# Moving the pieces of three side streams to other places of the tile steps

## The chip, the cores and the metric

The kernel runs on one core of a Trainium2 chip. The metric is the device time of one execution in microseconds (us), the median of several runs.

## What is computed

For each of 32 images of 64 channels and 128 x 128 pixels the reference does three stages, each added to the one before. All of it is float32.

```
# 1. deformable sampling attention: 1024 queries an image, 8 heads, 8 points a head
q_feat  = bilinear_sample(feature_map, ref)
queries = q_feat @ W_q.T
h       = gelu(layer_norm(q_feat @ W_o1 + b_o1, ln_g, ln_b))
points  = ref + (h @ W_o2 + b_o2) * 4.0 * scale
sampled = bilinear_sample(feature_map, points)
keys, values = sampled @ W_k.T, sampled @ W_v.T
h0 = softmax(scores(queries, keys)) applied to values
# 2. linear attention: 4 heads of 32, 4 memory columns
h1 = h0 + rmsnorm(context(softmax(q), softmax(k), v) @ w_out + b_out) + layernorm(h0)
# 3. 16 experts of 128, the best two of them weighted
x2 = layernorm(h1); moe = sum over the top 2 of w_e * expert_e(x2)
out = h1 + layernorm(x2 + moe) * gamma + beta
```

## The kernel before

The 32 images are worked in 16 pairs (j = 0 and 1 in a pair). `body(i)` is one turn of the main loop, and there are 17. A body has 16 **tile steps** g = 0 to 15, one tile of 128 queries each; steps 0 to 7 work for image 0 of the pair, steps 8 to 15 for image 1. Each engine runs its own copy of `body` in its own program order, and engines meet through semaphores alone, so an instruction that waits holds up all that stands behind it on that engine.

In a step TensorE (PE) does, in order, these tile works: the transposes of the sampled corners (`sample_T`, line 458), the experts' first layer for half of them (`up(g, 0)`, line 603), the transposed output of the tile before (`output`, lines 629 and 630), four transposes of gated inputs (`inputs_T`, line 391, into `xt`), keys and values (`sample_kv`, line 476), the second layer (`down(g, 0)`, line 618), `up(g, 1)`, `inputs_T`, `down(g, 1)`. ScalarE (ACT) copies each result out of PSUM: `sampT`, `yT`, relu into `hid` (line 919), `moe`, `xgT`, `kv_sb`, relu, `xgT`. VectorE (DVE) makes the gated inputs `xg`, weighs the gathered corners of the next tile (`wbuf`), multiplies keys by the query and sums (`scores`), and every fourth step averages the values (`attend`). GpSimd (POOL) gathers corners from DRAM, some tiles ahead; SyncE loads images (`img`) and stores the corner maps.

Both `sample_kv` and `up` write the PSUM tile `hb`. `sample_kv` waits for the relu of `up(g, 0)`, and `up(g, 1)` waits for ACT's copy `kv_sb`. `down(g, 0)` waits for ACT's copy `moe` of the tile before.

Between the tile works stand **places**, where `next(...)` runs the next piece of a side stream on that engine:

- `attn`, the linear attention and the gate: six places a step on each engine (place 1 ahead of `up(g, 0)` or its relu, place 2 behind it, place 3 behind `output`, place 4 behind `sample_kv`, place 5 behind `up(g, 1)`, place 6 at the end). Image 1 of the pair before goes through steps 1 to 7, image 0 of this pair through steps 9 to 15. Attention has a chain of its own through all three engines, with one PSUM tile `cb`, filled and emptied 14 times.
- `side`: the corner map of the next pair (`chunk`, steps 0 to 7) at five places a, b, c, d, e of a step on PE and ACT (a ahead of place 1 of `attn`, b behind `output`, c behind place 4, d behind place 5, e at the end), and the query network of the next pair (`queries`, from step 8), on PE and ACT at the two places b and d, and on VectorE at two (A ahead of `attend`, B at the end).
- `fin`, the last layer norm (`finish`), from steps 0 and 8, at two places a step on ACT and VectorE.

A `yield` in a stream ends its piece, so n yields between two pieces put the second n places on; on VectorE `yield END` does it, and `yield from idle(n)` stands for n of them. On VectorE `step(...)` interleaves the pieces of several streams at a place, so that a piece whose next instruction needs its own last one gives way to another.

Of the kernel before, what the change touches and what calls it, by code (L numbers as in the profile page):

```python
# [19 lines left out]
TILES = NQ // 128  # L20
# [22 lines left out]
def build(nc, x, interp, ref, ident, headmask, descend, wqT, wkT, wvT, wo1, bo1, lng, lnb, wo2, bo2,  # L43
# [3 lines left out]
    with ctx:  # L47
# [339 lines left out]
        def _(pe):  # L387
# [32 lines left out]
            def queries(n):  # L420
                u = XA_USES - 5

                for t0, nt in QO:
# [17 lines left out]
                yield  # L441
# [38 lines left out]
            def idle(n):  # L480
                for _ in range(n):
                    yield
# [4 lines left out]
            def attention(i, j):  # L487
# [16 lines left out]
                yield  # L504
# [12 lines left out]
                yield  # L517

                for u in range(2):
# [7 lines left out]
                    yield from idle(2)  # L527
# [7 lines left out]
                yield  # L535
# [9 lines left out]
                yield  # L545
# [4 lines left out]
                yield  # L550
# [13 lines left out]
                yield  # L564
# [7 lines left out]
                yield from idle(6)  # L572
# [59 lines left out]
            def body(i, first=False, second=False, maps=True, last=False):  # L632
                for g in range(S2):
# [15 lines left out]
                    if g < TILES:  # L649
                        next(side, None)  # L650
# [18 lines left out]
                    if g < TILES:  # L669
                        next(side, None)  # L670
# [9 lines left out]
                    if g < TILES:  # L680
                        next(side, None)
# [23 lines left out]
        def _(act):  # L705
# [40 lines left out]
            def queries(n, par):  # L746
                u = XA_USES - 5

                if past(n, S2, -S2):
                    act.wait_ge(k_used, n * S2 - S2)  # L750

                for t0, nt in QO:
# [12 lines left out]
                yield  # L765
# [3 lines left out]
                yield  # L769
# [4 lines left out]
                yield  # L774
# [3 lines left out]
                yield  # L778
# [34 lines left out]
            def attention(i, j):  # L813
# [3 lines left out]
                yield  # L817
# [3 lines left out]
                yield  # L821
# [11 lines left out]
                yield  # L833
# [10 lines left out]
                yield  # L844

                for u in range(2):
# [5 lines left out]
                    yield  # L852
# [3 lines left out]
                    yield  # L856
# [3 lines left out]
                yield from idle(4)  # L860
# [3 lines left out]
                yield  # L864
# [3 lines left out]
                yield  # L868
# [5 lines left out]
                yield from idle(3)  # L874
# [17 lines left out]
                yield  # L892
# [3 lines left out]
                yield  # L896
# [8 lines left out]
                yield from idle(3)  # L905
# [28 lines left out]
            def finish(i, j):  # L934
                yield
                yield
# [3 lines left out]
                yield  # L940
# [4 lines left out]
            def body(i, par, first=False, second=False, maps=True, last=False):  # L945
                for g in range(S2):
# [21 lines left out]
                    if g < TILES:  # L968
                        next(side, None)
# [19 lines left out]
                    if g < TILES:  # L989
                        next(side, None)  # L990
# [8 lines left out]
                    if g < TILES:  # L999
                        next(side, None)  # L1000
# [26 lines left out]
        def _(dve):  # L1027
# [42 lines left out]
            def queries(n, par):  # L1070
                yield END
                yield END
# [4 lines left out]
                yield END  # L1077
# [398 lines left out]
```

## Time and profile before

| | |
|---|---|
| runs | 3676.38, 3686.06, 3691.97 us; median 3686.06 us |
| profiled execution, own time | 3682.74 us |
| its span | 3680.9 us |
| one body with all streams | 211.4 to 215.4 us |
| instructions | 90047 |

The profile names for each instruction its engine, line, duration and the idle time of its engine just before it, with what ended that idle time. Most instructions of ACT and VectorE are issued by helpers, so that lines 715 (copy), 718 (square), 741 to 744 (seed of a reciprocal root) and 1051 (tensor-tensor) recur; the names of the tiles tell which is meant. A row on a stretch gives its start and end, its length, then the busy time and number of instructions of PE, of PE's weight loads, of DVE (VectorE), ACT and POOL, then the granted TensorE clock as a share of full speed, the busy share of the DMA engines, and GB/s.

### The profile page before, as it was taken

How to read it: one execution, taken by the hardware profiler on the slowest of the kernel's cores; microseconds unless marked ns; L12 is line 12 of the kernel's file. 1: busy time of each engine (PE TensorE's matmuls, PEld its weight loads, DVE VectorE, ACT ScalarE, POOL GpSimd, SP SyncE). 2: the span in 40 equal slices, each digit the busy share in tenths (PEclk: the TensorE clock that was granted, in tenths of full speed). 3: DMA queues.
4: the chain of work that ended last, by engine and by line, in shares of the span. 5: the costliest groups of instructions: out<-in, count | busy, mean ns of one | idle time of the engine just before them, and what ended most of it. 6: DMA issues, size and time to landing. Idle time of an engine off the chain costs nothing.

```text
span 3680.9 us, 90047 instructions
## 1 busy us (share of the span) xinstructions
PE 3183.1 (86%) x36896; PEld 2752.9 (75%) x36896; DVE 2797.9 (76%) x4768; ACT 2127.1 (58%) x4401; POOL 2253.4 (61%) x2052
## 2 busy tenths in 40 slices
PE   2475989989898988989899898989899898998887
PEld 1355878778787877878787787878778787877776
DVE  1148788887878878787887878788787878878863
ACT  1233656656565665657566665756566575655554
POOL 0177777666665757666675766667576666757700
PEclk9977999999999999999999999999999999999999
DMA  4694956748394764839376583938567393843300
GB/s 147 213 328 128 288 165 216 232 143 275 100 306 128 227 214 151 269 103 309 121 232 207 166 261 116 305 114 255 178 186 241 123 302 110 262 149 97 89 4 7
DMA packets 681990, 686.98 MB, mean 187 GB/s; under 512 B 76156, under 2 KB 599408, under 8 KB 665072
## 3 DMA queue, kind: packets, MB, share of 16 engines
q1 hardware_dynamic: 583280, 412.66, 36.6%
q0 software_dynamic: 98304, 268.57, 22.7%
q8 instruction: 296, 4.85, 0.5%
q14 instruction: 110, 0.90, 0.1%
HBM read 406.34 MB, written 274.73 MB: 185 GB/s over the span
## 4 chain that ended last, share of the span: by engine, by line
PE 50%; DVE 24%; ACT 11%; DMA 5%; issue 4%; SPq 3%; POOL 3%; DVEq 0%; POOLq 0%; ACTq 0%
PE hb L603 10%; PE yb L618 9%; PE st L458 6%; ACT hid L919 5%; DVE kv_sb L1051 5%; DMA img<-x_dram 5%; PE xa L391 5%; PE hb L476 4%; DVE wbuf L1051 4%; PE cb L391 3%; POOL gath L368 3%; PE xt L391 2%; PE xa L413 2%; DVE xg L1051 2%; PE cb L539 2%
## 5 line engine op out<-in xcount | busy, mean ns | idle before, releaser
L368 POOL DMA_INDIRECT gath<-corner_map,idx x2048 | 2253.2, 1100 | 1235.8 <-issue 614.9
L1051 DVE TENSOR_TENSOR wbuf<-gath,w 128x1024 f32<-128x1024 f32 x512 | 617.1, 1221 | 162.2 <-PE st L458 97.0
L919 ACT ACTIVATE hid<-hb 128x1024 f32<-128x1024 f32 x512 | 524.9, 1025 | 323.5 <-PE hb L603 313.8
L603 PE MATMUL hb<-xgT,w 64*128 64x128 f32 x8192 | 619.1, 293 | 101.6 <-ACT kv_sb L715 101.6
L603 PEld LDWEIGHTS hb<-xgT,w 64*128 64x128 f32 x8192 | 533.2, 196 | 199.7 <-issue 198.2
L618 PE MATMUL yb<-hid,w 128*64 128x128 f32 x8192 | 578.5, 283 | 92.9 <-ACT hid L919 44.8
L618 PEld LDWEIGHTS yb<-hid,w 128*64 128x64 f32 x8192 | 453.5, 139 | 179.5 <-ACT hid L919 102.3
L458 PE MATMUL st<-id_sb,wbuf 128*128 128x128 f32 x3328 | 433.2, 282 | 21.5 <-DVE wbuf L1051 21.5
L391 PE MATMUL xa<-id_sb,img 128*128 128x128 f32 x2048 | 351.2, 298 | 112.5 <-DVE outb L1401 58.6
L715 ACT ACTIVATE rows<-xa 128x512 f32<-128x512 f32 x512 | 306.7, 599 | 209.6 <-PE xa L391 208.2
L458 PEld LDWEIGHTS st<-id_sb,wbuf 128*128 128x128 f32 x3328 | 371.3, 144 | 51.9 <-issue 26.3
L391 PEld LDWEIGHTS xa<-id_sb,img 128*128 128x128 f32 x2048 | 246.0, 153 | 170.4 <-issue 84.3
L1051 DVE TENSOR_TENSOR xg<-gates,x 128x512 f32<-128x512 f32 x512 | 340.2, 687 | 33.4 <-PE xt L391 31.2
L715 ACT ACTIVATE sampT<-st 128x512 f32<-128x512 f32 x256 | 152.3, 595 | 362.3 <-PE st L458 362.3
L391 PE MATMUL xt<-id_sb,xg 128*128 128x128 f32 x2048 | 328.0, 285 | 2.0 <-DVE xg L1051 2.0
L476 PE MATMUL hb<-wkv,sampT 64*128 64x128 f32 x4096 | 319.0, 299 | 9.7 <-ACT sampT L715 6.4
L476 PEld LDWEIGHTS hb<-wkv,sampT 64*128 64x128 f32 x4096 | 268.8, 200 | 57.1 <-issue 50.1
L715 ACT ACTIVATE xgT<-xt 128x512 f32<-128x512 f32 x512 | 307.2, 600 | 6.0 <-PE xt L391 6.0
L715 ACT ACTIVATE kv_sb<-hb 128x1024 f32<-128x1024 f32 x256 | 261.6, 1022 | 81.3 <-PE hb L476 80.9
L391 PEld LDWEIGHTS xt<-id_sb,xg 128*128 128x128 f32 x2048 | 249.8, 149 | 18.4 <-issue 6.1
L1051 DVE TENSOR_TENSOR kv_sb<-kv_sb,q_sb 128x512 f32<-128x512 f32 x256 | 176.8, 691 | 18.6 <-ACT kv_sb L715 18.1
L1146 DVE TENSOR_REDUCE sc<-kv_sb 128x64 f32<-128x512 f32 x256 | 175.3, 685 | 4.5
(192 smaller groups left out, 4131.6 us busy)
## 6 DMA issues: line engine op xcount, KB each, us to landing
corner_map<-rows SPq DMA_DIRECT2D x224, 1024.0 KB
img<-x_dram SPq DMA_DIRECT2D x128, 1024.0 KB
gath<-corner_map,idx POOLq DMA_INDIRECT x2048
corner_map<-rows SPq DMA_DIRECT2D x32, 960.0 KB
out_dram<-outb SPq DMA_DIRECT2D x32, 256.0 KB, 3.6
interp_sb<-interp_dram SPq DMA_DIRECT2D x1, 1024.0 KB
w<-w_dram SPq DMA_DIRECT2D x1, 512.0 KB
w<-w_dram SPq DMA_DIRECT2D x2, 252.0 KB
```

The costliest lines, as they stand in the source:

```text
L368: pool.indirect_dma_start(gath[s][:, p, :], None, corner_maps[par].rearrange("y x c -> (y x) c"), bass.IndirectOffsetOnAxis(idx[par][:, g, ...
L391: return nc.tensor.transpose(dst, src, id_sb[:, :])
L413: last = mm(xa[j * C:(j + 1) * C, q * QR:(q + 1) * QR], rows[k % 2][:, j, 1 + y0 + r, :], interp_sb[:, (2 * qy + r) * QR:(2 * qy + r + 1) ...
L458: last = mm(st[:, (2 * h + q) * 128:(2 * h + q + 1) * 128], wbuf[h][:, k, 2 * q:2 * q + 2, :].rearrange("p s c -> p (s c)"), id_sb[:, :], ...
L476: last = mm(hb[:, b * 512 + q * 128:b * 512 + (q + 1) * 128], sampT[g % 2][half, q * 128:(q + 1) * 128], wkv[half, :], start=True, stop=True)
L539: mm(cb[:, 0:HID + 1], ek[:, t, :], va[:, t, :], start=(t == 0), stop=False)
L603: last = mm(hb[:, a * 512 + n * F:a * 512 + (n + 1) * F], w1[half, 4 * h + n, :], xgT[half, 4 * h + n, :], start=True, stop=True)
L618: last = mm(yb[a * C:(a + 1) * C, 0:128], w2[:, e * C:(e + 1) * C], hid[:, a, n, :], start=(h == 0 and n == 0), stop=(h == 1 and n == 3))
L715: return nc.scalar.activation(dst, src, ACT.Copy)
L919: nc.scalar.activation(hid[:, :, :, :].rearrange("p a n f -> p (a n f)"), hb[:, :], ACT.Relu).then_inc(h_relu, 1)
L1051: return V.tensor_tensor(out_, a, b, op)
L1146: V.reduce_sum(sc[:, g % 4, :, :].rearrange("p s h -> p (s h)"), kv_sb[:, 0, :].rearrange("p (n d) -> p n d", d=DH), AX).then_inc(scored, 1)
```

## The change

Pieces of the three streams stand at other places. No computation, semaphore or buffer is changed. In a body's numbering (attention of image 1 in steps 1 to 7; for image 0 add 8 to the step), written step.place:

| engine | piece | before | after |
|---|---|---|---|
| ACT | square of the centred input | 1.2 | 1.1 |
| VectorE | its row sum (line 1187) | 1.2 | 1.1 |
| VectorE | normalising, `xn` | 1.3 | 1.2 |
| VectorE | divide the softmaxed queries (`qn_ready`) | 3.1 | 2.6 |
| ACT | copy `qnT` | 3.3 | 3.2 |
| PE | product with `wout` (lines 548, 549) | 4.2 | 4.3 |
| ACT | copy `ms` | 4.2 | 4.1 |
| ACT | square and copy of the attention's output | 4.3 | 4.4 |
| VectorE | `xln` plus input | 4.2 | 4.3 |
| VectorE | row sum of the third norm (line 1239) | 5.3 | 5.1 |
| VectorE | top two, then gates | 6.3, 6.5 | 6.4, 6.6 |
| PE / ACT | transpose of the gates / its copy | 7.2 / 7.2 | 7.3 / 7.4 |

The query network gets all five places a to e on PE and ACT. PE's three products (line 427) go from 8b, 8d, 9b to 8a, 8d, 9c; the transposes of `os_` stay at 11b and the last product (line 445) goes from 11d to 11c. ACT's copies of them go from 8b, 8d, 9b to 8b, 8e, 9c; its square goes from 9d to 9e, the seed from 10b into the same piece at 9e, the exponential stays at 10d, the copy `hT` stays at 11b, the last copy goes from 11d to 11c. VectorE's last piece, the four weight products `w4`, goes from 12A to 13B. In `finish` the sum `outb` goes on VectorE from 8A to 8B, ACT's square from 9A to 8B (its seed stays at 9B), the scaling by the root from 9B to 10A and the last two additions from 10A to 11A; for the other image 8 steps earlier.

```diff
@@ PE, queries, attention, body
                     last.then_inc(xa_filled, 1)
+                    yield from idle((3, 4, 9)[u - XA_USES + 5])
                     u += 1
-                    yield
-                yield
-                yield
-                yield
...
                 transpose(cb[:, 0:128], cmT[:, :]).then_inc(cb_filled, 1)
-                yield
+                yield from idle(2)
...
                 mm(cb[:, 0:2 * C], id_sb[:, :], bout[:, :], start=False, stop=True).then_inc(cb_filled, 1)
-                yield
...
-                yield from idle(6)
+                yield from idle(7)
...
-                    if g < TILES:
-                        next(side, None)
+                    next(side, None)
@@ ACT, queries
+                yield from idle(1)
                 if past(n, S2, -S2):
                     act.wait_ge(k_used, n * S2 - S2)
...
+                    yield from idle((3, 3, 2)[u - XA_USES + 5])
                     u += 1
-                    yield
...
                 square(os_[:, :, :], oc[:, :, :], float(O1) ** -0.5).then_inc(o1_sq, 1)
-                yield
 
                 act.wait_ge(o1_dev, n + 1)
                 rsqrt_seed(st16[:, 1, :], st16[:, 2, :], st16[:, 3, :], st16[:, 4, :], 1.0, eps_sb[:, 0:1]).then_inc(o1_seed, 1)
-                yield
+                yield from idle(4)
@@ ACT, attention
                 banks = cb[:, :].rearrange("p (a r) -> p a r", a=2)
-                yield
 
                 act.wait_ge(cen_ready, n2 + 1)
                 square(sq[:, :, :], cen[:, :, :]).then_inc(sq_done, 1)
-                yield
+                yield from idle(2)
...
-                yield from idle(4)
+                yield from idle(5)
 
                 act.wait_ge(cb_filled, f0 + 9)
                 nc.scalar.activation(cm[:, :], cb[:, 0:128], ACT.Copy, scale=float(HD) ** -0.5).then_inc(cb_emptied, 1)
-                yield
 
                 act.wait_ge(cb_filled, f0 + 10)
                 copy(ms[:, :], cb[:, 0:2 * C]).then_inc(cb_emptied, 1)
-                yield
+                yield from idle(3)
...
-                yield from idle(3)
+                yield from idle(2)
@@ VectorE, attention
                 yield from centre(hj, cen[:, :, :], st8[:, 12, :], C, cen_ready)
-                yield END
 
                 dve.wait_ge(sq_done, n2 + 1)
...
-                yield END
+                yield from idle(1)
...
-                yield from idle(5)
+                yield from idle(6)
...
                 tt(qs[:, :, :], qs[:, :, :], bc(qst[:, 0, :], HD), ALU.subtract).then_inc(qmax_done, 1)
-                yield from idle(3)
+                yield from idle(2)
...
                 yield from centre(h1j, cen[:, :, :], st8[:, 12, :], C, cen_ready)
-                yield from idle(2)
 
                 dve.wait_ge(sq_done, n2 + 2)
                 V.reduce_sum(st8[:, 8, :], sq[:, :, :], AX).then_inc(dev_ready, 1)
-                yield from idle(2)
+                yield from idle(4)
```

## Rows read from the trace of the kernel before

**Rows 1.** The page's busy times, with shares of the span.

```profile
PE 3183.1 (86%) x36896; PEld 2752.9 (75%) x36896; DVE 2797.9 (76%) x4768; ACT 2127.1 (58%) x4401; POOL 2253.4 (61%) x2052
```

**Rows 2.** Busy time in stretches, here steps 1, 9, 11, 13, 15 of body 8.

```profile
1870.28:1886.41 16.13, 13.68 (x164) 12.29 (x161) 12.57 (x25) 10.38 (x25) 12.47 (x13) 0.89 0.92 290
...
1976.59:1990.91 14.32, 11.34 (x118) 9.99 (x117) 12.95 (x25) 8.00 (x19) 9.71 (x12) 0.88 0.33 95
...
2003.31:2023.77 20.46, 16.17 (x150) 14.02 (x149) 13.82 (x21) 8.84 (x15) 4.27 (x4) 0.83 0.34 130
...
2036.32:2049.83 13.51, 9.12 (x110) 7.69 (x108) 12.36 (x23) 6.64 (x17) 10.50 (x10) 1.00 0.34 99
...
2060.85:2070.79 9.94, 9.11 (x112) 7.75 (x110) 9.63 (x17) 5.10 (x9) 7.73 (x8) 1.00 0.32 95
```

**Rows 3.** Sums over bodies 2 to 14: steps 1, then 9, 11, 13.

```profile
sum 210.56, PE 178.72 PEld 160.65 DVE 163.34 ACT 135.52 POOL 163.04; mean PE 13.75 PEld 12.36 DVE 12.56 ACT 10.42 POOL 12.54
...
sum 193.18, PE 154.48 PEld 134.55 DVE 170.09 ACT 109.73 POOL 131.93; mean PE 11.88 PEld 10.35 DVE 13.08 ACT 8.44 POOL 10.15
...
sum 271.16, PE 215.92 PEld 187.10 DVE 179.11 ACT 115.02 POOL 56.00; mean PE 16.61 PEld 14.39 DVE 13.78 ACT 8.85 POOL 4.31
...
sum 182.13, PE 127.69 PEld 108.38 DVE 167.14 ACT 88.99 POOL 141.46; mean PE 9.82 PEld 8.34 DVE 12.86 ACT 6.85 POOL 10.88
```

**Rows 4.** Timeline of step 9, body 8: start, duration, instruction, idle before.

```profile
1986.36 2.08 PE L603 MATMUL hb<-xgT,w 64*128 64x128 f32 x16 [2.98 <-ACT kv_sb L715]
...
1979.69 1.02 ACT L919 ACTIVATE hid<-hb 128x1024 f32<-128x1024 f32 x1 [0.34 <-PE hb L603]
...
1984.01 0.21 ACT L741 ACTIVATE st<-st 128x16 f32<-128x16 f32 x1 [2.05 <-DVE st L1189]
...
1985.20 1.01 ACT L715 ACTIVATE kv_sb<-hb 128x1024 f32<-128x1024 f32 x1
...
1980.11 0.69 DVE L1063 SCALAR_TENSOR_TENSOR cen<-st,h 128x512 f32<-128x512 f32 x1
...
1981.89 0.67 DVE L1187 TENSOR_REDUCE st<-qs 128x8 f32<-128x512 f32 x1
...
1983.81 0.17 DVE L1189 SCALAR_TENSOR_TENSOR st<-st 128x8 f32<-128x8 f32 x1
```

**Rows 5.** Timeline of step 11, body 8.

```profile
2008.65 0.44 PE L391 MATMUL xa<-id_sb,os_ 128*128 128x128 f32 x2 [0.83 <-DVE os_ L1051]
2012.51 1.97 PE L391 MATMUL cb<-id_sb,qs 128*128 128x128 f32 x8 [3.42 <-DVE qs L1051]
...
2019.54 0.17 DVE L1218 RECIPROCAL rs<-cb 128x1 f32<-128x1 f32 x1 [4.82 <-PE cb L540]
```

**Rows 6.** Timeline of step 13, body 8.

```profile
2038.22 1.16 PE L603 MATMUL hb<-xgT,w 64*128 64x128 f32 x16
2040.65 0.43 PE L629 MATMUL yb<-b2bd,gT 128*128 128x64 f32 x2 [1.27 <-ACT yT L715]
...
2044.98 1.09 PE L618 MATMUL yb<-hid,w 128*64 128x128 f32 x16 [2.13 <-ACT moe L715]
...
2039.16 0.21 ACT L741 ACTIVATE st<-st 128x8 f32<-128x8 f32 x1 [3.43 <-DVE st L1228]
...
2044.10 0.63 ACT L718 ACTIVATE qs<-cen 128x512 f32<-128x512 f32 x1 [2.58 <-DVE cen L1063]
```

**Rows 7.** Timeline of step 12, body 8: ACT's copy `ms`.

```profile
2027.90 0.27 ACT L715 ACTIVATE ms<-cb 128x128 f32<-128x128 f32 x1
```

**Rows 8.** Granted clock in a stretch of step 9 (columns as in Rows 2).

```profile
1986.30:1988.50 2.20, 2.14 (x17) 1.95 (x18) 2.13 (x5) 0.46 (x2) 1.59 (x3) 0.50 0.35 106
```

**Rows 9.** Waits in total: us, times, longest.

```profile
POOL gath L368 <- DVE idx L1051: 407.4, 16, 160.2
...
POOL gath L368 <- DVE wbuf L1051: 213.6, 74, 6.6
...
PE xa L391 <- DMA img<-x_dram: 24.8, 26, 2.7
```

More of the change, by code:

```diff
@@ L516, in attention @@
                 mm(cb[0:33, 0:128], d33[:, :], id_sb[:, :], start=True, stop=True).then_inc(cb_filled, 1)
-                yield
+                yield from idle(1)
                 for u in range(2):
@@ L526, in attention @@
                     last.then_inc(cb_filled, 1)
-                    yield from idle(2)
+                    yield from idle((2, 2)[u])
                 pe.wait_ge(qn_ready, i * 2 + j + 1)
@@ L534, in attention @@
                 last.then_inc(cb_filled, 1)
-                yield
+                yield from idle(1)
                 pe.wait_ge(cb_emptied, f0 + 7)
@@ L563, in attention @@
                 last.then_inc(cb_filled, 1)
-                yield
+                yield from idle(1)
                 pe.wait_ge(cb_emptied, f0 + 12)
@@ L668, in body @@
                         down(i - 1, g, 0)
-                    if g < TILES:
-                        next(side, None)
+                    next(side, None)
                     if not first:
@@ L679, in body @@
                     next(attn, None)
-                    if g < TILES:
-                        next(side, None)
+                    next(side, None)
                     if g % TILES == TILES - 1:
@@ L747, in queries @@
                 u = XA_USES - 5
+                yield from idle(1)
                 if past(n, S2, -S2):
@@ L832, in attention @@
                 copy(ek[:, :, :].rearrange("p t c -> p (t c)"), cb[:, :]).then_inc(cb_emptied, 1)
-                yield
+                yield from idle(1)
                 act.wait_ge(cb_filled, f0 + 3)
@@ L843, in attention @@
                 copy(wqkv[C:C + 1, 2, :], cb[32:33, 0:128]).then_inc(cb_emptied, 1)
-                yield
+                yield from idle(1)
                 for u in range(2):
@@ L851, in attention @@
                          four[:, :, :, 1, :]).then_inc(cb_emptied, 1)
-                    yield
+                    yield from idle((1, 1)[u])
                     if u == 0:
@@ L904, in attention @@
                 nc.scalar.activation(tk[:, 5, :], tk[:, 4, :], ACT.Exp).then_inc(top_exp, 1)
-                yield from idle(3)
+                yield from idle(5)
                 act.wait_ge(cb_filled, f0 + 14)
@@ L967, in body @@
                         outputs_T(*done)
-                    if g < TILES:
-                        next(side, None)
+                    next(side, None)
                     if g % 4 == 0:
@@ L988, in body @@
                     next(attn, None)
-                    if g < TILES:
-                        next(side, None)
+                    next(side, None)
                     if not first:
@@ L998, in body @@
                     next(attn, None)
-                    if g < TILES:
-                        next(side, None)
+                    next(side, None)
                     if g % TILES == TILES - 1:
@@ L1070, in queries @@
             def queries(n, par):
-                yield END
-                yield END
+                yield from idle(2)
                 dve.wait_ge(xa_emptied, n * XA_USES + XA_USES - 2)
@@ L1090, in queries @@
                 tt(os_[:, :, :], os_[:, :, :], oc[:, :, :], ALU.mult).then_inc(gelu_in, 1)
-                yield END
+                yield from idle(1)
                 dve.wait_ge(gelu_exp, n + 1)
@@ L1272, in attention @@
                 dve.wait_ge(gates_ready, i * 2 + j + 1)
-                yield END
-                yield END
+                yield from idle(5)
             def gate_inputs(i, g):
@@ L1292, in finish @@
             def finish(i, j):
+                yield from idle(1)
                 dve.wait_ge(y_taken, i * S2 + TILES * (j + 1))
```

52 lines of the change are left out of this document (20 added, 32 removed).

## The prediction, made before the changed kernel was built or run

> **What bounds the kernel.** I read the page's busy times first: TensorE is busy for 86% of the span, VectorE for 76%, so no engine is full and the order of waits decides [rows 1]. Then I cut a late body into its steps with the view of busy time in stretches. The reader is to see that steps with the same tile work differ: step 15, which has hardly any side piece on TensorE, takes 9.94 us with 0.83 us of it idle, while step 11 takes 20.46 us with TensorE busy for 16.17 [rows 2]. Over the 13 bodies from 2 to 14, steps 1, 9, 11 and 13 take 16.20, 14.86, 20.86 and 14.01 us in the mean (210.56, 193.18, 271.16 and 182.13 by 13) [rows 3]. These four are where a placement can win. The timeline of each says why TensorE stood.
>
> Step 9: TensorE waits 2.98 us for ACT's copy `kv_sb` ahead of the second `up`. ACT was late since it stood 2.05 us ahead of a seed (line 741), and that waited for VectorE's small operation of line 1189, the last of a row-sum piece that VectorE ran in place 2, mixed with the weighing [rows 4]. Step 1 is the same chain for the other image. Step 11: TensorE waits 0.83 us for the gelu's result and then 3.42 us for the divided queries, both VectorE's; afterwards VectorE waits 4.82 us for TensorE's context. The two engines wait for each other in turn [rows 5]. Step 13: ACT stands 3.43 us at the start of the step for a row sum, so `sampT` and `yT` are late and TensorE waits 1.27 us; then ACT stands 2.58 us for the centred input ahead of the copy `moe`, and TensorE waits 2.13 us ahead of `down` [rows 6].
>
> The wait is not all: after the 2.98 us of step 9 the granted clock is 0.50, that is 1.2 GHz, and 16 matmuls of `up` take 2.08 us [rows 4, 8]; sixteen such at the head of step 13 take 1.16 us [rows 6]. After step 13's waits in body 8 the clock stays at 1.00 [rows 2]; in steps 1, 9 and 11 the mean over the step is 0.89, 0.88 and 0.83 [rows 2].
>
> **The change, part by part.** I replay each step with the durations of its own rows; times are from the step's start.
>
> *Step 9* starts at 1976.59. VectorE's centring ends at 4.2 (1980.80) [rows 4], and nothing ahead of it moves in sum: `outb`, 0.8 us, goes from 8A to 8B, both before it. ACT now has its square ahead of the first relu, so it squares at 4.25 to 4.9, and the relu that ran from 3.1 [rows 4] runs from 4.9 to 5.9. `sample_kv` needs that relu and would have come at about 4.1 (the product of 9b is gone from ahead of it): a new wait of 1.85 us. On VectorE the row sum follows the square at once: 0.67 us and two small ones, so the seed can start at 6.0 instead of 7.4 [rows 4]. Seed 0.85, `xgT` 0.6, `kv_sb` 1.0: copied at 8.5 instead of 9.6 [rows 4]. TensorE does `sample_kv` to 7.1, `down` to 8.2, the query product (9c) to 8.85 and goes on into `up` with no wait. The rest (1.16, 0.6, 0.6, 1.1) ends at 12.3. Against 14.86: **-2.6 us**. The waits are one of 1.85 in place of one of 2.98, and I take the clock as staying up, between the 2.13 us that did not lower it in step 13 [rows 2, 6] and the 2.45 us that did in step 1.
>
> *Step 1* in the same way: relu to 5.3, `kv_sb` copied at 8.4 instead of 10.0, `xn` ready at 10.4 as before, so TensorE now waits 0.7 us there; the step ends at 14.1 against 16.20, -2.1. But steps 1 to 7 run with a DMA share of 0.9 to 1.06, 0.92 in step 1 [rows 2], and TensorE already waits for `img` there in some bodies, 24.8 us in 26 waits [rows 9]. A shorter step 1 gives the same bytes less time. The give-back lies between 0 and 2.1; I take 1.3. **-0.8 us**.
>
> *Step 10*: ACT has the query network's seed at the end of step 9 (0.85 us, after VectorE's sum), so `sampT` and the copy `ek` behind it are late and TensorE waits some 0.3 us more: **+0.3 us**.
>
> *Step 11*: VectorE no longer waits for the finish's seed (its scaling stands at 10A, not 9B), the two last additions of `finish` (1.4 us) now stand behind the divided queries, and the division stands in place 6 of step 10, mixed with the gelu piece, ahead of the gated inputs (0.68 us each). Adding the pieces up in order, the divided queries are ready at 7.3 in place of 9.1, the gelu at 6.1 in place of 5.3. TensorE waits 1.6 and 0.8 in place of 0.83 and 3.42 [rows 5]: -1.8 us. If the clock stays up in that stretch another 1.6 us go; 2.4 us of waiting broken once by 0.4 us of work is so near both cases above that I take half: **-2.5 us**, bounds -1.8 and -3.4. Behind it VectorE reaches the context division just when TensorE has it, instead of waiting 4.82 us [rows 5], and the last query product, now at 11c, lets the index piece run early. So VectorE enters step 12 about 2 us earlier against TensorE.
>
> *Step 12* (and 4): ACT's `ms` now stands with `cm` ahead of the relu, but TensorE fills it only behind `output`. ACT stands there, in body 8 from 3.2 to 4.5; the copy that ended at 2028.17 [rows 7], 4.4 from the start, ends at 4.9, and 16 matmuls wait for it. **+0.5 us** in step 12, **+0.3** in step 4, where a chunk covers part. Bounds 0 and +1.3, what ACT stands there.
>
> *Step 13*: the four weight products and what goes with them (1.9 us of VectorE) leave step 12 for 13B, and with the 2 us above and TensorE's half more in step 12 the row sum that ended 2.8 into step 13 ends before it starts. The seed is then done at 0.4, `sampT` is not late, the centred input is ready at 4.3 instead of 7.8, and `moe` is copied at 5.2, ahead of `down`. Both waits [rows 6] go. The step comes to 10.4, step 15's 9.94 [rows 2] and a little for two pieces: **-3.6 us** against 14.01.
>
> *At nothing*: `qnT` a place early (ACT waits for TensorE's transposes, but the next copy that TensorE needs, `moe`, is a microsecond ahead of its use); the third norm's row sum at 5.1 and 13.1 (VectorE stands 0.7 to 1.7 us for the square, and the weighing behind it is due only a step later); top two and gates a place later (ready 1.9 into step 15, their transpose comes at 3.7); w4 (due in step 15). Their cover is VectorE's and ACT's slack in those steps; with it gone each costs its own 0.7 to 2 us.
>
> Sum for a body: -2.6 - 0.8 + 0.3 - 2.5 + 0.5 + 0.3 - 3.6 = -8.4 us. Fifteen bodies (1 to 15) have all of these steps with expert work: -126 us. The profiled execution took 3682.7 us, its span 3680.9; 3682.7 - 126 = 3557, and the median shown lies 3 us above the profiled one: **3558 us**. A measurement of this kernel can tell about 0.5% from no change, 18 us.
>
> Two rules of the Trainium skill bear on this, and the sum rests on neither. "TensorE: Matmul & The Clock Gate" (Part 1) says that the array's clock is at half rate by default and is released by sustained activity; the 1.2 GHz stretch agrees [rows 8], and by it more broken-up waits, as in the new step 11, need not spare the clock. "SBUF — State Buffer" (Reading the diagram) says that VectorE with two SBUF inputs and a GpSimd operation that reads SBUF lock each other out of a shared port pair; that speaks against packing VectorE more tightly beside the gathers.
>
> **The rivals.**
> B, the stalls of steps 9, 1 and 11 only move: ACT and VectorE now pass one chain (centring, square, row sum, seed, normalising) to and fro within two places, and each handover waits for whatever is in front. For it: the new 1.85 and 1.6 us waits of my own replay. Against it: the 4.82 us that VectorE has to give [rows 5]. Then only step 13 pays: -3.6 + 1.1 - 0.8 = -3.3 a body, 3682.7 - 50 + 3 = 3636 us.
> C, nothing comes back: step 1 keeps its 2.1, step 11 gets 3.4, steps 4, 10 and 12 cost nothing. -2.6 - 2.1 - 3.4 - 3.6 = -11.7, times 15 is -176: 3510 us. For it: ACT is busy for 58% only [rows 1]. Against: the DMA share.
> D, the moved pieces lie beside other work and change nothing: 3686 us. Against it: four of the moves touch exactly the instructions that end the waits [rows 4 to 6].
> E, slower: the square ahead of the relu (places 9.1 and 1.1). ACT waits there for VectorE with the relu behind it, and TensorE waits for the relu at `sample_kv`. If VectorE comes to the centring later than in [rows 4], each microsecond costs TensorE one, twice a body. It would have to be 4.8 us late to turn -8.4 into +1.2 a body, where slower begins; 5 us late gives 3683 - 126 + 150 + 3 = 3710 us. For it: `outb` and the average stand just ahead. Against: they are the same work as before.
> F, the gathers: VectorE is more densely busy, each gather instruction (1100 ns in the mean, 2253.2 us in 2048) gets longer, and POOL becomes the bound. It waits 407.4 and 213.6 us for VectorE's indices and free slots [rows 9], so 621 us, or 0.3 us for each gather, have to go first; 0.35 us each, 717 in all, would give 3686 + 96 = 3782 us. This is the port rule above; the trace speaks against it, since POOL runs ahead by tiles in steps where VectorE is busy for 12.36 of 13.51 us [rows 2].
>
> **How the numbers follow.** Forecast 0.57, B 0.17, C 0.12, D 0.05, E 0.06, F 0.03. The first three are faster: 0.86; D is the same: 0.05; E and F slower: 0.09. The range goes from C, a little below since the first and last bodies may gain too, to just above B: 3500 to 3650. D, E and F, 0.14, stay outside.
>
> **What would show it.** In a late body: step 13 near 10.4 us with ACT at its seed at once; step 9 near 12.3 with one wait of about 1.9 ahead of `sample_kv` and none ahead of the second `up`; step 11 near 18.4 with waits of 1.6 and 0.8 and the context's reader not waiting; steps 4 and 12 longer by under 1 us; waits for `img` up by about 1.3 a body. The prediction is wrong if VectorE is late at the centring of step 9, if the clock falls where I have it up, or if the waits for `img` take back more than step 1 gives.

## The result: 3494 us, outside the range

The changed kernel takes 3494.1 us in the median (3491.3 to 3498.1, 4 runs), the kernel before, on the same chip, 3681.2 us (3675.8 to 3692.0, 4 runs). The ratio is 0.9486, 95% interval 0.9460 to 0.9512: faster by 187 us where I had forecast 128 us. The direction and the places were right; the time lies 6 us below the low end of the range.

The page of the changed kernel: TensorE's busy share is 89% where it was 86 [rows 1], with the same instructions.

```profile
PE 3103.2 (89%) x36896; PEld 2676.2 (77%) x36896; DVE 2794.5 (80%) x4768; ACT 2122.0 (61%) x4401; POOL 2345.8 (67%) x2052
```

Sums over bodies 2 to 14 of the changed kernel, steps 1, 9, 11 and 13, the answer to [rows 3]. Divided by 13 these are 12.92, 11.46, 17.41 and 9.94 us.

```profile
sum 167.97, PE 159.47 PEld 141.82 DVE 149.87 ACT 132.92 POOL 135.55; mean PE 12.27 PEld 10.91 DVE 11.53 ACT 10.22 POOL 10.43
...
sum 149.00, PE 132.95 PEld 112.65 DVE 137.24 ACT 106.81 POOL 99.83; mean PE 10.23 PEld 8.67 DVE 10.56 ACT 8.22 POOL 7.68
...
sum 226.30, PE 199.05 PEld 170.07 DVE 204.35 ACT 117.47 POOL 90.94; mean PE 15.31 PEld 13.08 DVE 15.72 ACT 9.04 POOL 7.00
...
sum 129.28, PE 117.70 PEld 100.01 DVE 116.89 ACT 83.94 POOL 103.61; mean PE 9.05 PEld 7.69 DVE 8.99 ACT 6.46 POOL 7.97
```

Means of all steps that moved, worked out in the same way, in us; the others agree within 0.02:

| step | before | after | difference | forecast |
|---|---|---|---|---|
| 1 | 16.20 | 12.92 | -3.28 | -2.1 |
| 4 | 13.77 | 13.97 | +0.20 | +0.3 |
| 6 and 7 | 25.50 | 26.91 | +1.41 | +1.3 |
| 8 | 9.95 | 10.16 | +0.21 | 0 |
| 9 | 14.86 | 11.46 | -3.40 | -2.6 |
| 10 | 12.50 | 12.35 | -0.15 | +0.3 |
| 11 | 20.86 | 17.41 | -3.45 | -2.5 |
| 12 | 12.55 | 12.72 | +0.17 | +0.5 |
| 13 | 14.01 | 9.94 | -4.07 | -3.6 |
| sum | | | -12.4 | -8.4 |

Fifteen times -12.36 is -185 us. The two profiled executions behind the table differ by 191 us, and the other 6 were gained before body 2: its step 1 starts 18.5 us earlier (571.18 instead of 589.65), where body 1 alone would give 12.4. So the table holds all but those 6 us.

Step 9 of body 8 (it starts at 1881.69), changed kernel, timeline; the answer to [rows 4], with VectorE's sum `outb` at its new place as the first VectorE line. The relu waits for the square, `sample_kv` for the relu (1.12 us, 1.85 forecast), and nothing is left ahead of the second `up`. VectorE stands 0.70 us for the square.

```profile
1886.99 1.16 PE L473 MATMUL hb<-wkv,sampT 64*128 64x128 f32 x16 [1.12 <-ACT hid L910]
1889.84 1.16 PE L599 MATMUL hb<-xgT,w 64*128 64x128 f32 x16
...
1885.30 0.63 ACT L711 ACTIVATE qs<-cen 128x512 f32<-128x512 f32 x1 [0.59 <-DVE cen L1050]
1885.84 1.00 ACT L910 ACTIVATE hid<-hb 128x1024 f32<-128x1024 f32 x1
...
1882.11 0.67 DVE L1038 TENSOR_TENSOR outb<-x,moe 128x504 f32<-128x504 f32 x1
...
1884.58 0.68 DVE L1050 SCALAR_TENSOR_TENSOR cen<-st,h 128x512 f32<-128x512 f32 x1
1885.96 0.69 DVE L1171 TENSOR_REDUCE st<-qs 128x8 f32<-128x512 f32 x1 [0.70 <-ACT qs L711]
```

Step 11 of body 8 (starts at 1905.50), the answer to [rows 5]: waits of 0.85 and 0.69 us, and VectorE's wait for the context is down from 4.82 to 1.87.

```profile
1910.86 0.44 PE L391 MATMUL xa<-id_sb,os_ 128*128 128x128 f32 x2 [0.85 <-DVE os_ L1038]
1911.99 1.77 PE L391 MATMUL cb<-id_sb,qs 128*128 128x128 f32 x8 [0.69 <-DVE qs L1038]
...
1918.65 0.17 DVE L1202 RECIPROCAL rs<-cb 128x1 f32<-128x1 f32 x1 [1.87 <-PE cb L537]
```

Step 13 of body 8 (starts at 1936.24), the answer to [rows 6]: the square has no wait, `moe` is copied at 4.8 instead of 8.5, and `down` follows `sample_kv` at once. Below them is step 12's `ms`, the answer to [rows 7]: ACT stands 1.05 us for it.

```profile
1941.61 1.09 PE L614 MATMUL yb<-hid,w 128*64 128x128 f32 x16
...
1940.27 0.62 ACT L711 ACTIVATE qs<-cen 128x512 f32<-128x512 f32 x1
1940.79 0.21 ACT L708 ACTIVATE moe<-yb 128x64 f32<-128x64 f32 x1
...
1927.82 0.28 ACT L708 ACTIVATE ms<-cb 128x128 f32<-128x128 f32 x1 [1.05 <-PE cb L546]
```

### The profile page after: what moved, and what is told of

Same layout as the page of the kernel before. It is cut to its first block, busy times and chain, and to the rows that moved or that the text cites. A ratio compares the mean times of both kernels' runs of the same rounds, so it can differ in the third digit from the quotient of the medians.

```text
span 3489.5 us, 90046 instructions
## 1 busy us (share of the span) xinstructions
PE 3103.2 (89%) x36896; PEld 2676.2 (77%) x36896; DVE 2794.5 (80%) x4768; ACT 2122.0 (61%) x4401; POOL 2345.8 (67%) x2052
## 4 chain that ended last, share of the span: by engine, by line
PE 52%; DVE 20%; ACT 11%; DMA 6%; issue 4%; POOL 4%; SPq 4%; DVEq 0%; POOLq 0%; ACTq 0%
PE hb L599 10%; PE yb L614 9%; PE st L455 7%; ACT hid L910 6%; DMA img<-x_dram 5%; PE hb L473 5%; PE xa L391 5%; DVE wbuf L1038 4%; POOL gath L368 4%; DVE kv_sb L1038 3%; PE xa L413 2%; PE xt L391 2%; PE cb L391 2%; PE cb L536 2%; PE cb L550 2%
## 5 line engine op out<-in xcount | busy, mean ns | idle before, releaser
L368 POOL DMA_INDIRECT gath<-corner_map,idx x2048 | 2345.5, 1145 | 967.9 <-issue 618.5
L614 PE MATMUL yb<-hid,w 128*64 128x128 f32 x8192 | 566.8, 279 | 69.8 <-ACT hid L910 51.5
L599 PE MATMUL hb<-xgT,w 64*128 64x128 f32 x8192 | 591.4, 284 | 15.5 <-ACT kv_sb L708 13.3
L599 PEld LDWEIGHTS hb<-xgT,w 64*128 64x128 f32 x8192 | 507.7, 188 | 111.2 <-issue 108.0
L614 PEld LDWEIGHTS yb<-hid,w 128*64 128x64 f32 x8192 | 443.5, 137 | 154.8 <-ACT hid L910 115.7
L455 PEld LDWEIGHTS st<-id_sb,wbuf 128*128 128x128 f32 x3328 | 369.2, 143 | 52.0 <-issue 26.9
L473 PE MATMUL hb<-wkv,sampT 64*128 64x128 f32 x4096 | 312.0, 294 | 36.2 <-ACT hid L910 27.4
L391 PE MATMUL xt<-id_sb,xg 128*128 128x128 f32 x2048 | 319.4, 279 | 0.3 <-DVE xg L1038 0.3
L391 PEld LDWEIGHTS xt<-id_sb,xg 128*128 128x128 f32 x2048 | 239.4, 145 | 18.0 <-issue 5.9
```

Source lines behind the costliest of these rows:

```text
L368: pool.indirect_dma_start(gath[s][:, p, :], None, corner_maps[par].rearrange("y x c -> (y x) c"), bass.IndirectOffsetOnAxis(idx[par][:, g, ...
L391: return nc.tensor.transpose(dst, src, id_sb[:, :])
L455: last = mm(st[:, (2 * h + q) * 128:(2 * h + q + 1) * 128], wbuf[h][:, k, 2 * q:2 * q + 2, :].rearrange("p s c -> p (s c)"), id_sb[:, :], ...
L473: last = mm(hb[:, b * 512 + q * 128:b * 512 + (q + 1) * 128], sampT[g % 2][half, q * 128:(q + 1) * 128], wkv[half, :], start=True, stop=True)
L599: last = mm(hb[:, a * 512 + n * F:a * 512 + (n + 1) * F], w1[half, 4 * h + n, :], xgT[half, 4 * h + n, :], start=True, stop=True)
L614: last = mm(yb[a * C:(a + 1) * C, 0:128], w2[:, e * C:(e + 1) * C], hid[:, a, n, :], start=(h == 0 and n == 0), stop=(h == 1 and n == 3))
```

## The experiments

Each kernel is named by the one thing that it has otherwise. Its times stand beside runs of the kernel before on the same chip; means of steps are those of bodies 2 to 14 of its profiled execution. One body is worth 15 times its difference in the total. The waits for images in steps 6 and 7 vary: the two steps together took 25.6 to 27.9 us in the kernels below that leave the image loads alone, and 26.9 in the changed kernel. So a part's effect is read from its own step, and a total can stray from it by 15 times such a difference.

### The opening of attention: alone, and undone

```diff
 (on the kernel before)
@@ ACT: attention
-                yield
                 act.wait_ge(cen_ready, n2 + 1)
                 square(sq[:, :, :], cen[:, :, :]).then_inc(sq_done, 1)
-                yield
+                yield from idle(2)
@@ VectorE: attention
                 yield from centre(hj, cen[:, :, :], st8[:, 12, :], C, cen_ready)
-                yield END
...
-                yield from idle(5)
+                yield from idle(6)
```

> The kernel before with the opening of attention alone at its new places: ACT's square at 1.1 and 9.1, VectorE's row sum behind its centring there, the normalising at 1.2 and 9.2. Theory (VectorE is the second bound in steps 9 to 11): steps 1 and 9 get shorter by some 3.3 us each as in the changed kernel, but TensorE gains 3 us on VectorE and VectorE only 1, so about 2.4 us come back as a longer wait for the divided queries in step 11; with 1.4 us back at the image waits, a body gets 2.5 to 3 us shorter: 3640 us. Rival (the terms of my sum are independent of each other): steps 1 and 9 pay in full and step 11 stays at 20.9: 5.3 us a body, 3602 us.

Measured: 3605.0 us (3599.0 to 3608.3), ratio 0.9785 (0.9751 to 0.9820). Sums of steps 1, 9 and 11:

```profile
sum 171.00, PE 159.50 PEld 141.86 DVE 159.26 ACT 132.72 POOL 134.54; mean PE 12.27 PEld 10.91 DVE 12.25 ACT 10.21 POOL 10.35
...
sum 154.32, PE 131.11 PEld 113.44 DVE 142.07 ACT 89.40 POOL 97.99; mean PE 10.09 PEld 8.73 DVE 10.93 ACT 6.88 POOL 7.54
...
sum 269.24, PE 213.49 PEld 184.66 DVE 179.61 ACT 115.01 POOL 75.78; mean PE 16.42 PEld 14.20 DVE 13.82 ACT 8.85 POOL 5.83
```

Steps 1 and 9 are 13.15 and 11.87 us, 3.05 and 2.99 shorter, and step 11 stays at 20.71. The rival holds: the gain was not passed on to step 11. Two smaller pieces came back: 0.6 us in step 10, which grew to 13.08 us, where TensorE waits for a small VectorE result (`d33`), and another 0.6 us in steps 2 to 8, most of it at the images of step 6.

Undone in the changed kernel, the same edit the other way round:

> The changed kernel with the opening alone put back: square and row sum at 1.2 and 9.2, normalising at 1.3 and 9.3. Theory (VectorE second bound): steps 1 and 9 go back to about 16.2 and 14.9, but step 11 loses its two waits (1.56 us and the slow clock), so 3.9 us a body more: 3553 us. Rival (independent terms): 5.3 us a body more, step 11 unchanged at 17.4: 3574 us.

Measured: 3541.6 us (3538.2 to 3550.8), ratio 0.9622 (0.9586 to 0.9659). Neither: step 1 goes back by 2.68 to 15.60 us, but step 9 by 1.55 alone, to 13.01, and step 11 stays at 17.20. With the other parts in place the opening is worth half as much in step 9 as alone, since the wait that it removes has become shorter by their work: TensorE waits 1.97 us for `kv_sb` in all 13 bodies, where it was 2.98, and the step runs at the full clock in 8 of them. Both runs speak against my theory that step 11 answers to step 9.

### The division of the queries undone

```diff
                 tt(qs[:, :, :], qs[:, :, :], bc(qst[:, 0, :], HD), ALU.subtract).then_inc(qmax_done, 1)
-                yield from idle(2)
+                yield from idle(3)
...
                 tt(qs[:, :, :], qs[:, :, :], bc(qst[:, 2, :], HD), ALU.mult).then_inc(qn_ready, 1)
-                yield from idle(5)
+                yield from idle(4)
```

> The changed kernel with VectorE's division of the softmaxed queries back at 3.1 and 11.1, behind the first gated inputs. Theory (its place is what shortened step 11): ready at 8.3 in step 11 in place of 6.4, so TensorE waits about 3.1 us there in place of 1.56, and step 11 grows by 1.6 to 2.8 us with the clock; nothing in step 3: 3518 to 3536 us. Rival (step 11 was shortened by what VectorE no longer waits for or does ahead of it, finish and seeds): step 11 changes by under 0.5 us, 3494 to 3502 us.

Measured: 3518.6 us (3516.2 to 3524.7), ratio 0.9555 (0.9530 to 0.9580). Step 11 has 19.96 us, +2.56, as the theory has it. The total grew by only 25 us, since steps 6 and 7 are 0.9 us a body shorter in the profiled execution. In step 11 of body 8 (timeline) the gelu is no longer late and the divided queries are, by the same 3.42 us as in [rows 5]:

```profile
1924.18 0.42 PE L391 MATMUL xa<-id_sb,os_ 128*128 128x128 f32 x2
1928.02 1.61 PE L391 MATMUL cb<-id_sb,qs 128*128 128x128 f32 x8 [3.42 <-DVE qs L1038]
```

### Finish undone: whole, its first piece, its last pieces

```diff
 (the first piece, outb, at 8A)
-                yield from idle(1)
                 dve.wait_ge(y_taken, i * S2 + TILES * (j + 1))
...
-                yield from idle(1)
+                yield from idle(2)
 (the scaling at 9B and the last additions at 10A)
                 yield from link(tt(outb[:, :, :], outb[:, :, :], bc_mid(gamma[:, :], TILES), ALU.mult))
-                yield from idle(2)
+                yield from idle(1)
...
                 yield from link(tt(outb[:, :, :], outb[:, :, :], bc(fst[:, 5, :], C), ALU.mult))
-                yield from idle(2)
+                yield from idle(1)
```

> The changed kernel with finish back at its old places on both engines. Theory (its last two additions, 1.4 us of VectorE, stand ahead of the divided queries again): step 11 grows by 1.4 us or a little more with the clock and the other steps hardly change: 3517 us. Rival (VectorE has that slack since it reaches the context before TensorE anyway): under 0.4 us a body, 3494 to 3500 us.

Measured with both, and ACT's square at 9A: 3557.7 us (3550.3 to 3563.9), ratio 0.9653 (0.9629 to 0.9677). This is the largest part that was undone, 63 us, and most of it is not where I had it: step 11 grows by 1.2, but step 9 by 3.1, to 14.52 us. So I split it.

> The changed kernel with VectorE's sum outb alone back at 0A and 8A, ahead of the average. Theory (what my replay of steps 1 and 9 missed: at A this piece waits for ACT's copy moe and stands ahead of the average, so the centring comes 0.6 to 1.2 us later and TensorE, waiting behind the relu that waits for the square, is late by the same and more with the slow clock): step 9 grows by 0.6 to 3 us and step 1 by 0.3: 3508 to 3540 us. Rival (its place is neutral, as I had it): under 0.2 us a body, 3494 us.

Measured: 3526.2 us (3524.0 to 3531.9), ratio 0.9576 (0.9546 to 0.9607). Step 9 has 13.86 us (180.13 by 13), +2.4, and step 1 13.15, +0.2. In the timeline of steps 8 and 9 (step 9 starts at 1899.77), `outb` at 8A waits 1.09 us for ACT's `moe`, the centring starts 4.1 us into step 9 instead of 2.9, and TensorE waits 2.38 us instead of 1.12:

```profile
1893.84 0.68 DVE L1038 TENSOR_TENSOR outb<-x,moe 128x504 f32<-128x504 f32 x1 [1.09 <-ACT moe L708]
...
1903.84 0.69 DVE L1050 SCALAR_TENSOR_TENSOR cen<-st,h 128x512 f32<-128x512 f32 x1
...
1906.25 1.16 PE L473 MATMUL hb<-wkv,sampT 64*128 64x128 f32 x16 [2.38 <-ACT hid L910]
```

> The changed kernel with the scaling and the last two additions of finish on VectorE back at 9B and 10A (1B and 2A). Theory (the other half of finish: 1.4 us of additions ahead of the divided queries): step 11 grows by 1.0 to 1.4 us, step 9 not at all: 3509 to 3515 us. Rival (all that finish cost came through step 9): under 0.3 us a body, 3498 us.

Measured: 3528.4 us (3524.6 to 3535.8), ratio 0.9580 (0.9548 to 0.9612). Step 11 has 18.95 us, +1.5, a little over the forecast's 1.0 to 1.4; its waits are 1.86 us for the gelu and 0.44 to 0.69 for the queries. Step 10 has +0.3 and step 9 stays at 11.46. The two places are as the two theories have them, but this time is 13 us above its forecast. In steps 1 and 9 to 11 the halves give +2.3 and +1.9, the whole +4.5 us: with both undone step 9 has the same wait of 2.38 us, and the slow clock behind it in every body instead of 10 of 13.

### The weight products back at 12A

```diff
                 tt(idx[par][:, :, :], idxf[:, :, :], bc(gbase[:, :], PT), ALU.add).then_inc(idx_ready, 1)
-                yield from idle(4)
+                yield from idle(1)
```

> The changed kernel with VectorE's four weight products (1.9 us) back at 12A. Theory (step 13 was freed by VectorE's lost waits in step 11, the weight products were not needed for it): the seed of step 13 slips by 1.9 us but is still done before sampT is due; step 13 grows by 0 to 0.6 us: 3494 to 3503 us. Rival (moving the products out of step 12 is what freed step 13): the two waits of step 13 come back by up to 1.9 us or more a body: 3522 us.

Measured: 3517.4 us (3506.4 to 3518.0), ratio 0.9554 (0.9522 to 0.9585). Step 13 has 11.36 us, +1.42. The seed is as I said, begun 0.84 us into the step and done before `sampT` is due. But the centred input comes 1.9 us later too, the square waits for it 1.65 us, the copy `moe` stands behind the square, and `down` waits 1.22 us (timeline of step 13 of body 8, from 1948.22):

```profile
1954.88 1.09 PE L614 MATMUL yb<-hid,w 128*64 128x128 f32 x16 [1.22 <-ACT moe L708]
...
1949.06 0.21 ACT L734 ACTIVATE st<-st 128x8 f32<-128x8 f32 x1 [1.43 <-DVE st L1212]
...
1954.00 0.63 ACT L711 ACTIVATE qs<-cen 128x512 f32<-128x512 f32 x1 [1.65 <-DVE cen L1050]
```

Neither wins whole: the products carry 1.4 of step 13's 4.1 us, not all of it and not nothing. The profiled execution is 3506.4 us, the fastest of the four, and its steps 6 and 7 are 0.9 us a body shorter than in the changed kernel.

### The query network at two places again

The functions `queries` and the loops `body` of TensorE and ACT are those of the kernel before; VectorE's is as changed.

> The changed kernel with the query network of TensorE and ACT back at its two places b and d a step (8b, 8d, 9b, 11b, 11d; square 9d, seed 10b); VectorE's pieces as changed. Theory (the five places matter only through the last product at 11c, which lets VectorE's index piece start 1.5 us earlier, and the seed in step 9): step 13 grows by 1.0, step 11 by nothing or loses the 0.54 us wait: +0.9 to +1.5 us a body, 3508 to 3517 us. Rival (the finer places carry a large share of the gain, in steps 8 to 11): 3 us a body or more, 3540 us.

Measured: 3525.7 us (3515.6 to 3536.3), ratio 0.9574 (0.9541 to 0.9607), above the theory's time and below the rival's. Step 13 has 11.24 us (146.16 by 13), +1.30, by the same wait for `moe` (1.10 us) as in the run before; steps 8 to 12 together change by under 0.2. Steps 6 and 7 are 0.9 us a body longer, at the images. So the finer places of the first products are worth next to nothing, and step 8 is even 0.2 us shorter without them. What is left for step 13 is the last product: in step 11 of body 8 VectorE waits 1.64 us for its copy `o`, as before the change (1.65), where it waits 0.27 in the changed kernel. The last product was not moved by itself, so its share is read from this wait.

### The square behind the relu

```diff
                 banks = cb[:, :].rearrange("p (a r) -> p a r", a=2)
+                yield
...
                 square(sq[:, :, :], cen[:, :, :]).then_inc(sq_done, 1)
-                yield from idle(2)
+                yield
```

> The changed kernel with ACT's square back at place 2 of steps 1 and 9, behind the relu; VectorE's row sum stays at place 1. Theory (the chain through square, row sum, seed and kv_sb bounds these steps, and the relu ahead of it only swaps one wait for another): in step 9 the 1.1 us wait at sample_kv goes and a wait of about the same size comes back at the second up, +0 to 0.3 us; in step 1 the chain starts 1.1 us later, +0.9 us: 3508 us. Rival (a square ahead of the relu is a loss in itself): step 9 gets 1 us shorter: 3480 to 3490 us.

Measured: 3511.9 us (3503.8 to 3525.2), ratio 0.9541 (0.9505 to 0.9578). Step 1 has 14.05 us, +1.13, step 9 11.72, +0.25: the theory holds. The wait at `sample_kv` goes, and a wait of the same size stands ahead of the second `up` (timeline of step 9 of body 8):

```profile
1897.74 1.16 PE L473 MATMUL hb<-wkv,sampT 64*128 64x128 f32 x16
1901.69 1.16 PE L599 MATMUL hb<-xgT,w 64*128 64x128 f32 x16 [1.03 <-ACT kv_sb L708]
```

### `ms` undone

```diff
 (TensorE: wout at 4.2; ACT: ms at 4.2, the two pieces behind it at 4.3)
                 transpose(cb[:, 0:128], cmT[:, :]).then_inc(cb_filled, 1)
-                yield from idle(2)
+                yield
...
                 mm(cb[:, 0:2 * C], id_sb[:, :], bout[:, :], start=False, stop=True).then_inc(cb_filled, 1)
+                yield
...
                 nc.scalar.activation(cm[:, :], cb[:, 0:128], ACT.Copy, scale=float(HD) ** -0.5).then_inc(cb_emptied, 1)
+                yield
...
                 copy(ms[:, :], cb[:, 0:2 * C]).then_inc(cb_emptied, 1)
-                yield from idle(3)
+                yield
...
                 copy(cen[:, :, :], two[:, :, 1, :]).then_inc(cb_emptied, 1)
-                yield from idle(2)
+                yield from idle(3)
```

> The changed kernel with the product with wout back at 4.2 and 12.2 on TensorE, ms back at 4.2 and ACT's two pieces behind it at 4.3. Theory (a small loss that the change brought, 0.2 us in steps 4 and 12): 0.4 us a body faster, 3488 us. Rival (ACT's two pieces at 4.4, behind kv_sb, are what matters, for the relu and the row sum): slower by up to 1 us a body, 3509 us.

Measured: 3488.6 us (3467.6 to 3494.1), ratio 0.9453 (0.9416 to 0.9490). Steps 4 and 12 have 13.78 and 12.55 us, 0.19 and 0.17 shorter. By the steps the theory holds; the totals alone, 5 us apart with overlapping runs, would not tell it.

### The image loads: half the bytes, and first in the queue

```diff
 (half the bytes)
+                part = CROWS * W // (2 if n > 1 else 1)
-                sp.dma_start(img[k % 2][:, :],
-                             x[bass.ds(n * 128, 128), k * CROWS * W:(k + 1) * CROWS * W]).then_inc(img_loaded[k % 2], 16)
+                sp.dma_start(img[k % 2][:, 0:part],
+                             x[bass.ds(n * 128, 128), k * CROWS * W:k * CROWS * W + part]).then_inc(img_loaded[k % 2], 16)
 (first in the queue, together with the ms edit)
                     load(n, k)
-                    if k:
-                        store(n, par, k - 1)
+                    if k > 1:
+                        store(n, par, k - 2)
...
+                store(n, par, CHUNKS - 2)
                 store(n, par, CHUNKS - 1)
```

> The changed kernel, but from the third pair on only the first half of each image chunk is loaded, so the other half of the pixels are those of an earlier chunk and the output is not the reference's. Theory (a shorter step 1 was given back since steps 1 to 7 are paced by the DMA engines): the waits for img, 1.9 us a body, and their jitter go; steps 6 and 7 take 13.4 and 11.1 in place of 15.2 and 11.7: 2.4 us a body, 3460 us. Rival (the load is late since the SyncE queue issues it late, behind waits of its own): the waits stay above 1.2 us a body, 3485 to 3494 us.

Measured: 3456.4 us (3453.7 to 3461.3), ratio 0.9389 (0.9356 to 0.9422). Steps 6 and 7 have 13.58 and 11.10 us, as the theory has it; the next run says why that does not settle it.

> The changed kernel with ms as in the run before it (3488 us), and on the SyncE queue each image load ahead of the map store that was issued just before it. Theory (the image waits are a matter of which transfer goes first, since only some of the bytes are due): the waits for img fall from 1.9 to under 0.5 us a body, 3466 us. Rival (the DMA engines are full in steps 1 to 7, so the wait only moves to the stores, ahead of the chunks that reuse rows): 3485 to 3492 us.

Measured: 3454.1 us (3449.4 to 3456.2, 5 runs), ratio 0.9373 (0.9348 to 0.9399), with all bytes moved. The `ms` edit alone stands at 3488.6, so the order in the queue is worth some 34 us (by the two ratios 29 us, and their intervals do not meet). Totals of the waits in the changed kernel, then in this one, which has no row for `img` any more and 10.4 us of ACT's waits for stores in its place, and its sum of step 6, 13.43 us each, where the changed kernel has 198.03 by 13, 15.23:

```profile
PE xa L391 <- DMA img<-x_dram: 36.1, 25, 2.9
...
ACT rows L710 <- DMA corner_map<-rows: 10.4, 10, 3.7
...
sum 174.54, PE 172.47 PEld 154.10 DVE 131.24 ACT 110.95 POOL 134.94; mean PE 13.27 PEld 11.85 DVE 10.10 ACT 8.53 POOL 10.38
```

So the images were not late because the DMA engines were too full for all of it, as I had it: every byte is still moved, and their busy share in step 6 of body 8 is 1.02, with no wait, where it was 1.04 with one of 1.72 us. The timeline of SyncE in the changed kernel, ahead of step 6 of body 8 (from 1844.80), shows what held the load. These are the instructions that issue the transfers:

```profile
1831.56 2.70 SPq L325 DMA_DIRECT2D corner_map<-rows  x2
1834.37 5.14 SPq L331 DMA_DIRECT2D out_dram<-outb  x1
1839.63 1.71 SPq L302 DMA_DIRECT2D img<-x_dram  x1
```

SyncE first waits for ACT's `rows`, then issues the map store and the store of the output, and only then the load that step 6 needs. In all 13 bodies that load is issued 5.0 to 5.9 us ahead of step 6. With the load first it is 14.3 us, and in most bodies its instruction takes 0.34 us. So the rival named ahead of the run with half the bytes, a load that is issued late, holds. That run issues its load as late as the changed kernel, 5.4 to 6.7 us ahead; fewer bytes hid it.

## Why the prediction was off

**What held.** The four steps, and the waits in them, are those that paid. The forecast's new waits came where it put them: at `sample_kv` in step 9, at the gelu in step 11, at `ms` in steps 4 and 12. Step 12's +0.17 and step 4's +0.20 lie inside their bounds. Rivals D, E and F did not come about as a whole, and the stalls did not merely move, as B has it. But E's mechanism is there and was measured from the other side: with the centring 1.2 us later TensorE waits 1.26 us more. F's too has a small trace: gathers take 1145 ns in the mean (2345.5 us in 2048) instead of 1100, and VectorE waits no longer for them than before (64.6 us in total for 65.0); why they take longer was not tried.

**What failed** is the size of three terms, all from the replay. They gave 2.9 of the 4.0 us a body that the sum is short of.

*Step 1, -3.3 for -2.1.* The prediction has "`xn` ready at 10.4 as before". The row sum now stands ahead of the weighing, so the seed is done 2.4 us earlier, and VectorE's normalising, mixed with the weighing, is through at 9.4. The second `up` begins at 7.7, ahead of the forecast's copy at 8.4, and the wait behind it is 0.59 us.

*Step 11, -3.45 for -2.5.* The gelu and the queries were ready 0.8 and 0.9 us earlier than in my count; the waits were 0.87 and 0.69 us in the mean, not 1.6 and 0.8. The clock term was half of 1.6 us, and 8 of 13 bodies paid the slow clock: there the guess was good. VectorE still waits 1.87 us for the context, which I had at nothing.

*Step 9, -3.4 for -2.6.* The prediction has VectorE's centring end at 4.2 and says that "nothing ahead of it moves in sum: `outb`, 0.8 us, goes from 8A to 8B, both before it". I moved the work and forgot its wait. At 8A `outb` waits for ACT's copy `moe`, in the kernel before by 0.28 us in each body:

```profile
1970.04 0.68 DVE L1051 TENSOR_TENSOR outb<-x,moe 128x504 f32<-128x504 f32 x1 [0.28 <-ACT moe L715]
```

At 8B there is no wait. The centring ended 3.57 us into step 9 instead of 4.21, and since relu, `sample_kv` and the seed all stand behind it in one chain, that 0.64 us is most of the 0.8. Of it 0.28 us is this wait, and 0.2 us is step 8, which I had unchanged: it grew from 9.95 to 10.16 us, so VectorE, running ahead, came earlier against TensorE. The rest is small differences. The wait explains more of what the move is worth than of my error. With TensorE's query product at 8a, ahead of `up`, ACT's relu and `moe` come 0.8 us later, and an `outb` left at 8A waits 1.09 us; that is why undoing this piece alone costs 2.6 us a body in steps 1 and 9, its waits and the slow clock together.

**Smaller terms.** Step 13 fell to step 15's 9.94, -4.1 for -3.6; step 10's seed cost nothing in the balance. The clock was read from one body: "After step 13's waits in body 8 the clock stays at 1.00", but in 6 of the 13 bodies behind [rows 3] step 13 has 0.88 with the same waits for `yT` and `moe`, and takes 14.6 us instead of 13.5. So 2.13 and 2.45 us are not the two sides of a bound, between which the forecast took the clock of step 9 as staying up. The give-back has the right size, 1.4 for 1.3, and the wrong cause: the waits for images grew by 0.95 us a body, from 0.95 to 1.90, and the rest is the slow clock behind three of them; the last run above is without these waits although all bytes are moved.

**The range.** Seven of the nine terms erred on the slow side, and rival C, in which nothing comes back, gave -11.7 a body from the same terms. The result went below it although 1.4 us did come back in steps 6 and 7. I had let the range reach only 10 us below C; one term wrong by 0.7 us a body uses that up, and five were wrong by 0.4 to 1.2. There is also a slip of addition: 3557 and 3 are 3560, not 3558. The miss of the range itself is partly chance. Fifteen times -12.36 from the forecast's starting point, 3686, gives 3501, just inside; the 6 us of the first bodies and a kernel before that is 5 us faster with a fourth run, 3681.2, put it outside.

**Where the gain comes from.** By the parts undone one at a time, in us a body in their own steps: opening 4.2, finish 4.5, division 2.6, weight products 1.4, the query network's places, by its last product at 11c, 1.3, `ms` -0.4. They do not add up to 12.4 and need not: the opening was worth 6.0 in steps 1 and 9 alone and 4.2 at the end, and the last two that gained act on one wait, for `moe` in step 13. Pieces not undone on their own (the third norm's row sum, top two, gates, `qnT`) stay untested.

## What to carry to other kernels

When a piece is moved to another place of an engine's program, move its wait with it: what it waited for at the old place is time that everything behind it gets back, and in a chain that runs through several engines the busiest one gains it too. The wait has to be taken from the new program, not from the old trace: here it was 0.28 us before, and would have been 1.09 us among the other moves. Ask of every load in a queue not only how many bytes are ahead, but when it is issued, and what the queue waits for before that; putting each load ahead of one store was worth about as much here as halving the loads. And when all terms of a sum rest on the same replay, their errors can share a sign (seven of nine here), so the range should be widened as a whole.

## What the hardware showed that was not expected

The same wait does not always cost the clock. With `outb` at 8A, step 9 has the wait of 2.38 us in each body, and 10 of 13 bodies take 14.2 us and 3 take 12.65. Two of them, in stretches (start and end, length, busy times, granted clock):

```profile
1899.77:1912.41 12.64, 10.16 (x118) 8.67 (x116) 11.67 (x24) 7.89 (x20) 7.99 (x8) 1.00 0.30 85
2101.79:2116.02 14.23, 11.73 (x119) 9.93 (x117) 12.31 (x24) 7.90 (x20) 7.28 (x8) 0.88 0.24 66
```

In step 11 of the changed kernel, with waits of 0.85 to 0.91 and 0.69 us in every body, 8 of 13 run at 0.91 and take 18.0 us, 5 at 1.00 and take 16.4:

```profile
1705.78:1722.19 16.41, 14.33 (x150) 12.22 (x148) 15.70 (x29) 8.98 (x15) 6.98 (x6) 1.00 0.45 137
1905.50:1923.52 18.02, 15.94 (x150) 13.67 (x149) 15.70 (x29) 9.08 (x15) 6.98 (x6) 0.91 0.50 162
```

Step 1 shows it with the opening undone: TensorE waits 2.45 us for `kv_sb` in each body, and 8 of 13 bodies take 16.0 to 16.3 us, 5 take 14.65. So a wait's price in these rows is its length, or its length and about 1.6 us more. It can be higher still: with all of `finish` undone the same 2.38 us in step 9 took 10 bodies to 14.2 us and 3 to 15.5, at a mean clock of 0.78. The Trainium skill, in "TensorE: Matmul & The Clock Gate" (Part 1), has activity release a clock that is halved by default. The rows agree in that the clock falls behind waits, to 0.50 in [rows 8], and is back at 1.00 in later steps; that half is the default no row here shows. They show besides that the busy pattern of one step does not settle it.
